# A bias chunk, W2's total and the hidden scales in another order in a kernel's opening

### What does this kernel compute?

```python
# first sublayer, on xn = layernorm(x)
sig = sigmoid(xn @ W_ret + b_ret)
ret = scan(0.5 * s_t + 0.5 * carry)           # along the sequence
h = layernorm(xn + ret) * ln1_scale + ln1_bias
ffn = gelu_tanh(h @ W1 + b1) @ W2 + b2        # 256 -> 1024 -> 256
x = x + layernorm(h + ffn) * ln2_scale + ln2_bias
# second sublayer
g = gelu(layernorm(x) @ ternary(W_fc).T)      # 256 -> 1024
x = x + (layernorm(g) * ln_w + ln_b) @ ternary(W_proj).T
```

### What does the change do?

In TensorE's list, the bias product of chunk 6 goes from behind the transposes of xhat to ahead of them, and the total for W2 goes between the transposes of the first and of the second half of xhat's columns. In VectorE's list, `hidden_scales` goes ahead of xhat's low parts, without the addition of b1, which stays behind them as `full_bias`. In the first layer of block 0, TensorE makes the eight products with xhat's high parts of chunks 0 and 1 first, and then the four with its low parts.

```diff
--- before.py
+++ after.py
@@ -898,6 +898,8 @@
                 link(dve.scalar_tensor_tensor(gelu_sq, w1s_total[:], float(H), gelu_sq, ALU.mult, ALU.add))
                 power_roots(slice(S_GELU, S_LNB + 1), sq_all[:, S_GELU:S_LNB + 1])
                 powers(slice(S_GELU, S_LNB + 1), w2_scaled, 1)
+
+            def full_bias():
                 dve.wait_ge(b1_products, 1)
                 dve.tensor_tensor(b1_full[:], b1_sums, column("b1"), ALU.add).then_inc(b1_ready, 1)
 
@@ -1219,8 +1221,9 @@
             low_parts(1, x0T_hi, x0T_lo, x0_hi, x0_lo, ring_banks(0))
             normalise(0, xhat, hs, "h", xhat_first, XHAT_BY_VECTOR)
             w1_low()
+            hidden_scales()
             low_parts(0, xhT_hi, xhT_lo, xh_hi, xh_lo, ring_banks(2))
-            hidden_scales()
+            full_bias()
             threshold(0)
             w2_low(0)
             for k in range(BLOCKS):
@@ -1234,8 +1237,10 @@
                 for j in range(n):
                     pe.matmul(bank, warm[:, 0:P], warm[:], start=True, stop=True)
 
-            def transposes(src, done, banks=transposed_to(), freed=None):
+            def transposes(src, done, banks=transposed_to(), freed=None, between=None):
                 for m in range(KC):
+                    if m > 0 and between is not None:
+                        between()
                     if freed is not None:
                         pe.wait_ge(y_ready, nth(freed, TILES, 2 * m + 2))
                     for t in range(TILES):
@@ -1245,6 +1250,10 @@
             def over_partitions(dst, src, done):
 
                 pe.matmul(dst, ones[:], src, start=True, stop=True).then_inc(done, 1)
+
+            def w2_total():
+                pe.wait_ge(sums_w2, 1)
+                over_partitions(w2_sums, sq_sum[:, S_W2:S_LNB + 1], totals_w2)
 
             def w1_totals():
 
@@ -1358,6 +1367,24 @@
                     mm = products(ring[c % NG][:], ((w1_hi[:, kc, cols_c], xhT_lo[:, kc]),),
                                   first=False, last=kc == KC - 1)
                 mm.then_inc(up1, 1)
+
+            def first_two_chunks():
+
+                for c in range(2):
+                    for kc in range(KC):
+                        if c == 0:
+                            pe.wait_ge(xh_hi, kc + 1)
+                            pe.wait_ge(w1_lo_done, kc + 1)
+                        cols_c = slice(c * P, (c + 1) * P)
+                        products(ring[c][:], ((w1_hi[:, kc, cols_c], xhT_hi[:, kc]),
+                                              (w1_lo[:, kc, cols_c], xhT_hi[:, kc])), first=kc == 0, last=False)
+                for c in range(2):
+                    for kc in range(KC):
+                        if c == 0:
+                            pe.wait_ge(xh_lo, kc + 1)
+                        mm = products(ring[c][:], ((w1_hi[:, kc, c * P:(c + 1) * P], xhT_lo[:, kc]),),
+                                      first=False, last=kc == KC - 1)
+                    mm.then_inc(up1, 1)
 
             def down_first(k, c):
                 pe.wait_ge(g1_lo, nth(k, FC, c + 1))
@@ -1448,7 +1475,9 @@
 
             def step(k):
                 for c in range(FC + LAG):
-                    if c < FC and runs(k) and not (c < EARLY1 and starts_early(k)):
+                    if k == 0 and c == 0:
+                        first_two_chunks()
+                    elif c < FC and runs(k) and not (c < EARLY1 and starts_early(k)) and (k, c) != (0, 1):
                         up_first(k, c)
                     if k == 0 and c == ABS_FC_AT:
                         pe.wait_ge(w2_scaled, 1)
@@ -1575,16 +1604,14 @@
                 bias_products(1 + 2 * m, 1 + 2 * (m + 1))
                 pe.wait_ge(hs_ready, m + 1)
                 gates_by_high(1, m)
-            bias_products(FC - 3, FC - 2)
+            bias_products(FC - 3, FC - 1)
             keep_warm(WARM_XHAT)
             pe.wait_ge(xhat_first, 1)
             pe.wait_ge(xhat_ready, 1)
-            transposes(xhat, xh_transposed, ring_banks(2))
+            transposes(xhat, xh_transposed, ring_banks(2), between=w2_total)
             for m in range(KC):
                 gates_by_low(1, m)
-            pe.wait_ge(sums_w2, 1)
-            over_partitions(w2_sums, sq_sum[:, S_W2:S_LNB + 1], totals_w2)
-            bias_products(FC - 2, FC)
+            bias_products(FC - 1, FC)
 
             for k in range(BLOCKS):
                 step(k)
```

### What does the profiler show before the change?

One profiled execution on the slowest core, in us unless ns is written; L12 is line 12 of the kernel. 1 busy time (PEld: TensorE's weight loads), 2 busy tenths in 40 slices (PEclk: granted clock), 3 DMA queues, 4 the chain that ended last, 5 costly groups with the idle time before them and its releaser, 6 DMA issues.

```text
span 199.6 us, 3626 instructions; the slowest of 8 cores (198.9 to 199.6 us)
## 1 busy us (share of the span) xinstructions
PE 188.4 (94%) x1299; PEld 129.6 (65%) x1299; DVE 158.3 (79%) x375; ACT 142.0 (71%) x225; POOL 166.1 (83%) x200
## 2 busy tenths in 40 slices
PE   7599999999999999999999999999999999999980
PEld 2247765779556686677656786667676686666760
DVE  0888969986999998996795938936399669987993
ACT  2156989995698477997466535757599998797910
POOL 3427779989878899878999999899969996989872
PEclk9999999999999999999999999999999999999996
DMA  4399940300001200000000000110000000300113
GB/s 135 97 307 310 252 142 0 106 6 0 0 3 33 72 3 2 0 0 3 0 0 3 0 0 0 56 53 0 2 5 2 0 3 0 105 0 3 53 43 115
DMA packets 7569, 9.54 MB, mean 48 GB/s; under 512 B 512, under 2 KB 6912, under 8 KB 7552
## 3 DMA queue, kind: packets, MB, share of 16 engines
q1 hardware_dynamic: 7120, 9.05, 14.8%
q10 hardware_dynamic: 432, 0.28, 0.5%
HBM read 7.22 MB, written 2.10 MB: 47 GB/s over the span
## 4 chain that ended last, share of the span: by engine, by line
PE 71%; DVE 14%; POOL 7%; issue 3%; DMA 2%; ACT 0%; DVEq 0%; POOLq 0%
PE ring L1280 29%; PE acc L1280 28%; POOL work L470 4%; PE front L1242 4%; PE front L1280 3%; PE front L1410 2%; DMA x_in<-x_dram 2%; PE front L1327 2%; DVE g2T_lo L1074 2%; DVE x0T_lo L989 1%; DVE work L1060 1%; DVE y L1049 1%; POOL x L394 1%; DVE acc L1034 1%; DVE front L1034 1%
## 5 line engine op out<-in xcount | busy, mean ns | idle before, releaser
L714 ACT ACTIVATE ring<-ring,b_full,w_scale 128x512 f32<-128x512 f32 x32 | 24.0, 749 | 20.0 <-PE ring L1280 19.9
L470 POOL TENSOR_TENSOR work<-work,square 128x512 f32<-128x512 f32 x26 | 32.9, 1268 | 4.5 <-ACT square L703 2.3
L1280 PE MATMUL acc<-w_hi,g1T_lo 128*128 128x256 f16 x128 | 34.9, 273 | 0.0
L1280 PE MATMUL acc<-w_lo,g1T_hi 128*128 128x256 f16 x128 | 34.9, 273 | 0.0
L1280 PE MATMUL acc<-w_hi,g1T_hi 128*128 128x256 f16 x128 | 34.9, 273 | 0.0
L1156 DVE SCALAR_TENSOR_TENSOR g1T_lo<-ring,part_inv,g1T_hi 128x512 f16<-128x512 f32 x32 | 23.5, 738 | 10.6 <-ACT g1T_hi L718 10.6
L1074 DVE SCALAR_TENSOR_TENSOR g2T_lo<-ring,gate_col,g2T_hi 128x512 f16<-128x512 f32 x32 | 23.8, 745 | 4.2 <-ACT square L703 2.9
L1280 PE MATMUL ring<-xhT_hi,w_lo 128*128 128x512 f16 x64 | 24.2, 379 | 0.0
L1280 PE MATMUL ring<-xhT_hi,w_hi 128*128 128x512 f16 x64 | 24.2, 379 | 0.0
L681 ACT ACTIVATE ring<-ring 128x512 f32<-128x512 f32 x32 | 19.1, 596 | 5.5 <-PE ring L1280 5.5
L750 ACT ACTIVATE g2T_hi<-ring,gate_col 128x512 f16<-128x512 f32 x32 | 22.0, 687 | 1.1
(11 more groups left out here) (245 smaller groups left out, 474.2 us busy)
## 6 DMA issues: line engine op xcount, KB each, us to landing
x_in<-x_dram SPq DMA_DIRECT2D x3, 512.0 KB, 5.6
out_dram<-y SPq DMA_DIRECT2D x6, 256.0 KB, 2.2
w_raw<-L_attn_W_dram SPq DMA_DIRECT2D x2, 512.0 KB, 8.0
x<-L_attn_W_dram SPq DMA_DIRECT2D x1, 1024.0 KB, 12.8
wfc_raw<-L_ffn_W_fc_dram SPq DMA_DIRECT2D x1, 1024.0 KB, 9.9
wproj_raw<-L_ffn_W_proj_dram SPq DMA_DIRECT2D x2, 512.0 KB, 11.9
rows<-rows_dram SPq DMA_DIRECT2D x1, 640.0 KB, 10.4
x_in<-x_dram SPq DMA_DIRECT2D x2, 256.0 KB, 4.3
```

The lines of the kernel that those rows point to most:

```text
L470: pool.tensor_tensor(total, total, square[:, square_home(b, c)], ALU.add).then_inc(sq_added, 1)
L714: act.activation(g[:], g[:], ACT.Gelu_apprx_tanh, bias=b1_full[:, c:c + 1], scale=w1_scale[:, 0:1]).then_inc(gelu1, 1)
L1280: mm = pe.matmul(dst, lhsT, rhs, start=first and n == 0, stop=last and n == len(parts) - 1, **kw)
```

### What were the times without the change?

| | before |
|---|---|
| time, median of 3 runs | 201.71 us (201.55 to 202.98) |
| the profiled execution's own time | 201.55 us |
| its span, the slowest core | 199.6 us |
| span of the eight cores | 198.9 to 199.6 us |
| granted TensorE clock, median of each die | 0.989, 0.991 |
| TensorE busy | 188.4 us (94%) |
| VectorE, ScalarE, GpSimd busy | 158.3, 142.0, 166.1 us |
| TensorE's share of the chain that ended last | 71% |

### What was expected?

The prediction took TensorE to set the pace in the opening, with no work removed; its one gain, about 0.40 us from filling the wait for xhat, gave -0.40 us of 201.71, so 201.3 us, range 200.8 to 202.0.

### Faster or slower?

New time over old: 1.0028, so close to no change.

The changed kernel takes 202.58 us (median of 21 runs, 201.74 to 209.66), the one before 201.73 us (201.26 to 207.23, 21 runs beside them): ratio 1.0028, 95% interval 1.0015 to 1.0042. By the ratio it is slower by about 0.6 us, where 0.4 us less were forecast. Runs in which one die ran at a lower clock are in these medians, but not in the ratio.

What follows compares the result with a forecast made beforehand.

Steps and rivals of the forecast that it cites:

- The gap in TensorE's opening: TensorE's 0.41 us wait for xhat: a bias chunk of about 0.45 us moved ahead of it, about 0.40 us less.
- W2's total between the transposes: TensorE's opening: needs ScalarE's sum of squares, there at 24.21 us, before the first four transposes end near 24.5; costs nothing.
- VectorE's low parts of xhat behind the scales: VectorE's opening: low parts take 1.29 us, end near 28.05, before TensorE asks for the second at 28.3; no new wait.
- the forecast's own way to the slower side: Opening: low parts come later than 28.3 us, TensorE waits 0.5 to 1 us, time 202.1 us.
- GpSimd's work behind the full bias moves by only 0.1 us, which has slack: GpSimd's work after b1's full bias in the opening: 0.1 us later, claimed to be covered by slack.
- If all of it reaches the end: Whole kernel: condition on the -0.40 us; GpSimd and VectorE in the last stretch's chain may swallow a part.

### Why was the prediction wrong?

The main cause of the 0.3% more: in block 1 GpSimd falls 1.2 us behind, because instructions of it run into long ones of VectorE and take up to 1.1 us longer. TensorE then waits for it, which costs 0.67 us at its x0 of block 2, and loses 0.25 us at VectorE's low parts of x2, since VectorE had itself waited 0.98 us for GpSimd. With GpSimd alone released by W2's scales instead of by b1's full bias, all other lists as changed, the end came 0.93 us earlier than in the changed kernel and 0.26 us ahead of the kernel before. (Times such as "at 7.83" are counted from the end of VectorE's last xhat tile in the opening.)

- The gap in TensorE's opening. The forecast said that one bias chunk fits into the 0.41 us wait for xhat and that the first product comes about 0.40 us earlier. Right: 0.49 us.
- W2's total between the transposes was to cost nothing. TensorE showed no wait for it.
- VectorE's low parts of xhat behind the scales were to end just in time, with no new wait. Wrong by 0.36 us: one small product of the scales took 0.55 us instead of 0.16, and ended within 0.01 us of GpSimd's W1 low parts, beside which it ran. TensorE waited 0.31 us. This was the forecast's own way to the slower side, but of that loss the stretch before block 1 got back a part, and TensorE was still 0.26 us ahead at block 1's transposes of xhat.
- The step that failed: "GpSimd's work behind the full bias moves by only 0.1 us, which has slack". The release did move by only 0.12 us. But GpSimd's durations were taken as fixed, and they depend on what VectorE runs beside them; and VectorE's own list had moved forward, which was counted as a gain only. GpSimd's second multiplication for W1 started at 7.83 before, 0.05 us ahead of VectorE's second low part of W2, and took 0.92 us. It started at 7.87 after, 0.19 us behind that low part, which had come forward from 7.88 to 7.68, and took 1.87 us. So x_bias came 0.59 us late. Of that, 0.29 us were left at GpSimd's first small instruction in block 1 (17.49 for 17.20), while VectorE's ternary instruction (128x1024, 1.28 us, it makes half of the ternary W_fc) had come forward from 17.66 to 17.44. GpSimd had to wait it out: 1.28 us instead of 0.19.
- That this last wait is what costs, and not the 0.6 us, was shown by cutting the ternary instruction to 8 columns in the changed kernel (the rest of that half of W_fc left out): GpSimd was as late at x_bias, both waits were gone, and the end came 0.93 us earlier. The other way round, one GpSimd instruction of 0.55 us more in the kernel before, with nothing else altered, moved its end by 0.38 us, and two by 0.93 us.
- "If all of it reaches the end": it does not. With GpSimd released earlier, and so with no wait for it, the changed kernel was 0.26 us ahead of the kernel before, not 0.40 or 0.49; VectorE's scan of block 1, 0.27 us earlier, sets the rest. With TensorE's two moves alone, the scales behind the low parts and the products in the old order, the scan came only 0.04 us earlier, and the end 0.03 us.

By the Trainium skill, "SBUF — State Buffer", section "SBUF: two separate sides", whichever of a VectorE instruction with two inputs in SBUF and a GpSimd instruction that reads SBUF starts first has the ports that they share for the whole of it, and the other is blocked. The trace agrees for GpSimd as the second: its 128x4 instruction, issued 0.05 us behind a VectorE one of 1.28 us, ended 0.05 us after it.

Open is how much of the meetings is due to GpSimd's 0.12 us and how much to VectorE's 0.2 us the other way, as no run moved only one of the two. The rows speak for VectorE: GpSimd's second multiplication was only 0.04 us later, so at VectorE's old start (7.88) it would still have been level with it or just ahead. And in the kernel before with one GpSimd instruction more, GpSimd's first small instruction of block 1 came at 17.46, about as late as in the changed kernel, and was through in 0.19 us, as the ternary instruction came at 17.66; there the next one was held (2.08 us for 1.03).

### What carries over to other kernels?

Where GpSimd and VectorE both run densely, a shift of one or two tenths of a microsecond in either can add nearly the length of a VectorE instruction to GpSimd's list (1.1 us here); so before moving work, look at which long two-input VectorE instruction each short GpSimd instruction just misses, and count a VectorE list that comes earlier as a shift too. An engine's slack at the place of the change is not its slack some 25 us on: look for the next instruction that another engine waits for. What releases an engine should be what it needs: here a wait for a value that GpSimd did not read there decided whether a gain of 0.26 us or a loss of 0.67 us came out.

### What did the runs show of the hardware that was not expected?

The hold is not always the same in the other direction. GpSimd's instructions beside a VectorE one of two SBUF inputs that had started 0.05 to 0.32 us ahead lost nearly all that was left of it: they took 1.28 us for 0.19, 2.08 for 1.03, 1.89 and 1.87 for 0.92, a loss of 0.95 to 1.09 us where 1.08 to 1.23 were left. With GpSimd first, it differed by what GpSimd ran. Beside its 128x256 subtraction of two tensors, VectorE's one-column product waited for its end (0.55 us for 0.16), and a 128x256 low part of VectorE, started 0.24 us behind the first of these subtractions, took 0.89 us for 0.47. Beside a GpSimd multiplication of one tensor, a long VectorE instruction hardly waited. In the kernel before, GpSimd's timeline

```profile
31.66 0.92 POOL L402 TENSOR_SCALAR y<-w_raw,w_inv 128x256 f32<-128x256 f32 x1
```

and VectorE's

```profile
31.71 1.49 DVE L920 SCALAR_TENSOR_TENSOR w_lo<-x,part_inv,w_hi 128x1024 f16<-128x1024 f32 x1
```

overlap: VectorE starts 0.05 us behind and takes 1.49 us where 1.27 is the least, 0.2 more, while GpSimd is at full speed. And GpSimd's inverse root of 128x4 (1.03 us, at 41.31 in the kernel before) was running when the ternary instruction started at 41.49, and neither was longer than elsewhere. By the same section of the Trainium skill, "SBUF — State Buffer", "SBUF: two separate sides", VectorE would have been held for the 0.87 us that were left in the first case; the trace differs, and it decides.
